# Cross-attention with the Q and output projections as three fp32r products, K and Q of one head group at a time, weight parts kept in DRAM, and the last output projections moved into the next pass

## The chip, the cores and the metric

The kernel runs on one core of one Trainium2 chip. The metric is the time of one execution in microseconds (us); lower is better. TensorE (PE) multiplies, with its weight loads shown as PEld; VectorE is DVE, ScalarE is ACT, GpSimd is POOL, and SyncE (SP) issues the DMAs.

## The reference

One decoder layer on x of shape (4, 256, 512): self-attention, cross-attention on a context of 1601 rows, and a feed-forward layer with 28 low-rank experts, each added to its input and normalised. The change is in the cross-attention (32 query heads of width 128 that share 8 K/V heads), cut here to what matters:

```python
def _L0_xattn_ref(query, kv, Wq, bq, Wkv, bkv, Wo, bo):
    B, L, _ = query.shape          # 4, 256
    Lk = kv.shape[1]               # 1601
    q = (query @ Wq + bq).reshape(B, L, NKV, G, HDIM)        # NKV = 8, G = 4, HDIM = 128
    k_, v_ = jnp.split(kv @ Wkv + bkv, 2, axis=-1)
    k = k_.reshape(B, Lk, NKV, HDIM)
    v = v_.reshape(B, Lk, NKV, HDIM)
    scores = jnp.einsum('blkgd,bmkd->bkglm', q, k) * scale
    attn = jax.nn.softmax(scores, axis=-1)
    o = jnp.einsum('bkglm,bmkd->blkgd', attn, v).reshape(B, L, NHEAD * HDIM)
    return o @ Wo + bo
```

## The kernel before

The four sequences (b = 0 to 3) follow one another. Each has a self-attention stage of four turns (m = 0 to 3, eight narrow heads each), then four cross-attention passes (p = 0 to 3), then the feed-forward layer. A pass handles two of the eight K/V heads (kv = 0, 1) and their eight query heads (n = 0 to 7).

A full-precision product of two fp32 matrices is made in most places from parts: each operand is kept as a high part in the format fp32r and a low part (the rest, in fp32r too), and three fp32r matmuls (high x high, high x low, low x high) are summed in PSUM. K, V, the scores and the weighted sum of V are done so. The Q projection (tiles `xt` and `stage`) and the output projection (`project`, tiles `ot` and `wob`) are plain fp32 matmuls; the trace shows two records for each of these.

A pass begins with 29 jobs in the order of the table `JOBS`: K of kv 0 (4 jobs), Q of its 4 heads, K of kv 1, Q of its heads, V (13 jobs). Each job is a run of matmuls into one of three rotating PSUM banks, then the high part by ACT, then the low part by DVE, which frees the bank (semaphore `freed`). Between jobs stand the scores of head 0, at the places that `S0_AT` gives: query rows 0 to 127 before one job, rows 128 to 255 before another. A block of scores is two units (half of the keys each) in the PSUM tile `sp4`, which holds just two units. DVE takes the row maxima of both units (`reduce_pair`), forms the exponent's bias `mb`, and ACT takes the exponentials (`exponentials`, into `pbuf`). The places at which DVE and ACT do this are bound to the table too:

```python
                        if j - 1 in S0_AT:
                            reduce_pair(0, S0_AT[j - 1], 0)
...
                        if j - 2 in S0_AT:
                            exponentials(0, S0_AT[j - 2], 0)
```

So DVE reads the maxima after the low part of the job behind the one that the scores stand ahead of, and ACT takes the exponentials after the high part one job later still. The wait ahead of a unit of scores, `pe.wait_ge(exp_ok, at(t, NU, u - 1))`, lets unit u start when unit u - 2 has been through the exponential.

Then the eight heads follow, in seven slots each. In a slot PE transposes two key tiles of `pbuf` (`turn_weights`), ACT and DVE split them into `ph` and `pl`, and PE multiplies the tiles of two slots back with V (`weigh`). Slots 0, 1 and 3 also hold the scores of the next head (`S_SLOT`), and the first slots' transposes wait for the first three exponentials of their own head. After a head ACT takes its sum out of PSUM, DVE multiplies it with the row reciprocals and POOL adds V's bias. The last head's slots 1 to 5 hold the output projections of heads 0 to 4 (`O_SLOT`); those of heads 5 to 7 close the pass, and DVE adds the result to `xres`.

All loads go through SP's single, ordered queue. One 1 MB tile `stage` holds in turn the context rows (one load of 800 KB in each self-attention turn), Wkv and Wq. POOL splits Wkv anew in each pass (`split_weights`) and the context's low part during self-attention; ACT makes the context's high part there, after heads 1, 3, 5 and 7. The output weights come in 256 KB loads into the four places of `wob`; heads 4 to 7 each wait until an earlier place has been used (`wo_used`).

Of the kernel before, what the change touches and what calls it, by code (L numbers as in the profile page):

```python
# [28 lines left out]
F32 = mybir.dt.float32  # L29
F32R = mybir.dt.float32r  # L30
# [32 lines left out]
PIECES = 4  # L63
# [5 lines left out]
NJ = len(JOBS)  # L69
RING = 3  # L70
# [5 lines left out]
assert NRING % RING == 0  # L76

SP_AT = ((112, 0, 400), (512, 400, 400), (1136, 800, 400), (1536, 1200, 402))
PAIR_AT = ((112, 0, 800), (1136, 800, 801))
S0_AT = {9: 0, 16: 1}  # L80
S_SLOT = {0: ((0, 0),), 1: ((0, 1),), 3: ((1, 0), (1, 1))}
EXP_SLOT = {2: 0, 5: 1}
O_SLOT = {1: 0, 2: 1, 3: 2, 4: 3, 5: 4}


def slot_at(n, s):

    return NJ + (8 * n - 1 if n else 0) + s + (1 if n and s >= 2 else 0)


def rden_at(n):

    return slot_at(n + 1, 1) + 1 if n + 1 < NHD else NRING - 1
# [12 lines left out]

def at(turn, per_turn, n):

    return turn * per_turn + (per_turn + n)


def build(nc, x, x_t, ctx_t, ws, wkv, wq, wo, bo_s, bo_x, wb, wga, wlb, rope, consts, out, nb=B):
    with ExitStack() as ctx:
# [11 lines left out]
        xt = sb("xt", [P, DC, S])  # L125
# [49 lines left out]
        kh = sb("kh", [P, 2, LKP], F32R)  # L175
        kl = sb("kl", [P, 2, LKP], F32R)
        vh = sb("vh", [P, KT, 256], F32R)
        vl = sb("vl", [P, KT, 256], F32R)
        qh = sb("qh", [P, 2, G * S], F32R)
        ql = sb("ql", [P, 2, G * S], F32R)  # L180
        wob = sb("wob", [P, 4, D])
        pbuf = sb("pbuf", [P, 2, TB, LKP])
        ph = sb("ph", [P, 3, 512], F32R)
        pl = sb("pl", [P, 3, 512], F32R)
        ot = sb("ot", [P, NHD, S])
# [5 lines left out]
        wqb = stage[:, :].rearrange("p (c n) -> p c n", c=DC)  # L191
# [12 lines left out]
        x_ld, xt_ld, rp_ld, f_ld, stage_ld, split, stored = (sem(n) for n in ("x_ld", "xt_ld", "rp_ld", "f_ld", "stage_ld", "split", "stored"))  # L204
        split_hi, split_lo, xr_ok, bias_ok, f_res = (sem(n) for n in ("split_hi", "split_lo", "xr_ok", "bias_ok", "f_res"))
        ln, ln_sd, xt_ps, xt_ok = (sem(n) for n in ("ln", "ln_sd", "xt_ps", "xt_ok"))
# [6 lines left out]
        wo_ld, wo_used = [sem(f"wo_ld{n}") for n in range(4)], sem("wo_used")  # L213
        job, job_hi, freed = sem("job"), sem("job_hi"), sem("freed")
        w_hi, sc_mm, mx_ok, mb_ok, exp_ok, rs_ok = (sem(n) for n in ("w_hi", "sc_mm", "mx_ok", "mb_ok", "exp_ok", "rs_ok"))
        tr_mm, hi_ok, pv_mm, rd_mm, oc_ok, ot_ok = (sem(n) for n in ("tr_mm", "hi_ok", "pv_mm", "rd_mm", "oc_ok", "ot_ok"))

        N_STAGE = 4 + NP
        N_CONST = 2 * 16
        N_LOAD = 4 + 3 * NP  # L220
# [8 lines left out]
        def _(sp):  # L229
            sp.dma_start(cst[:, :], consts).then_inc(c_ld, 16)  # L230
            sp.dma_start(box[:, :], bo_x).then_inc(c_ld, 16)
            for s_, n in ((x_ld, 32), (xt_ld, 16), (rp_ld, 16), (f_ld, 48), (stage_ld, 16 * N_LOAD),
                          (wq1_ld, 16), (wo1_ld, 16), *((s_, 32) for s_ in wo_ld), (stored, 16)):
                sp.sem_inc(s_, n)
# [7 lines left out]

            sp.dma_start(xt[:, :, :], x_t[0]).then_inc(xt_ld, 16)
            first_weights()
            sp.dma_start(xres[:, :, :], x[0]).then_inc(x_ld, 16)
            sp.dma_start(stage[:, :], wkv[0]).then_inc(stage_ld, 16)
            for b in range(nb):
                for m in range(NM - 1):
                    t = b * NM + m
                    sp.wait_ge(split, at(b, N_STAGE, 1) + m)  # L250
                    sp.dma_start(stage[:, 0:LK], ctx_t[b, m]).then_inc(stage_ld, 16)
                    sp.wait_ge(s_qkv, at(t, 5, 5))
                    sp.wait_ge(s_qkb, at(t, 2, 2))
                    sp.dma_start(wqkv[:, :], ws[m + 1, :, 0:W_QKV]).then_inc(wq1_ld, 16)
                    sp.wait_ge(s_y, at(t, 2, 2))
                    sp.dma_start(wos[:, :], ws[m + 1, :, W_QKV:W_QKV + D + 1]).then_inc(wo1_ld, 16)
                sp.wait_ge(split, at(b, N_STAGE, NM))
                sp.dma_start(stage[:, 0:LK], ctx_t[b, NM - 1]).then_inc(stage_ld, 16)
                sp.wait_ge(xt_ps, at(b, 4, 2))
                for p in range(NP):  # L260
                    t = b * NP + p
                    sp.wait_ge(split, at(b, N_STAGE, 5) + p)
                    sp.dma_start(wqb[:, :, :], wq[2 * p]).then_inc(stage_ld, 16)
                    sp.wait_ge(job, at(t, NJ, 8))
                    sp.dma_start(wqb[:, :, :], wq[2 * p + 1]).then_inc(stage_ld, 16)
                    sp.wait_ge(job, at(t, NJ, 16))
                    sp.dma_start(stage[:, :], wkv[p + 1]).then_inc(stage_ld, 16)
                    for n in range(NHD):
                        sp.wait_ge(wo_used, at(t, NHD, n - 3))
                        sp.dma_start(wob[:, n % 4, :], wo[NHD * p + n]).then_inc(wo_ld[n % 4], 16)  # L270
# [13 lines left out]
            for load, primed, in_sequence in ((x_ld, 32, 32), (xt_ld, 16, 16), (rp_ld, 16, 16), (wq1_ld, 16, 16 * NM),  # L284
                                              (wo1_ld, 16, 16 * NM), (stage_ld, 16 * N_LOAD, 16 * N_LOAD)):
                sp.wait_ge(load, primed + nb * in_sequence + (32 if load is x_ld else 16))
# [3 lines left out]
        def _(pool):  # L290
# [10 lines left out]
            pool.sem_inc(split, N_STAGE)  # L301
            pool.sem_inc(bias_ok, 2 * TB)
            pool.wait_ge(c_ld, N_CONST)
            pool.sem_inc(ot_ok, NHD)
            nc.gpsimd.memset(vx[:, :, :], 0.0).then_inc(s_vz, 1)
            wstage = stage[:, :].rearrange("p (c n) -> p c n", c=DC)

            def low_part(k, lo, hi, src, n):

                pool.wait_ge(split_hi, (n - 1) * PIECES + k + 1)  # L310
                part = nc.gpsimd.tensor_tensor(lo, src, hi, ALU.subtract)
                part.then_inc(split_lo, 1)
                if k == PIECES - 1:
                    pool.wait_ge(split_lo, n * PIECES)
                    pool.sem_inc(split, 1)

            def split_weights(n):

                for k in range(PIECES):
                    nc.gpsimd.tensor_copy(wkvh[:, k, :], wstage[:, k, :]).then_inc(w_hi, 1)  # L320
                for k in range(PIECES):
                    pool.wait_ge(w_hi, 2 * PIECES * n + k + 1)
                    nc.gpsimd.tensor_tensor(wkvl[:, k, :], wstage[:, k, :], wkvh[:, k, :], ALU.subtract).then_inc(w_hi, 1)
                pool.wait_ge(w_hi, 2 * PIECES * (n + 1))
# [30 lines left out]
        def _(act):  # L355
# [18 lines left out]
            for b in range(nb):  # L374
                act.wait_ge(s_vz, b + 1)
                for m in range(NM):
# [14 lines left out]
                    for h in range(HB + 2):  # L391
# [23 lines left out]
                copy_xt(b, 0)  # L415
                for p in range(NP):
# [540 lines left out]
```

## Time and profile before

| | |
|---|---|
| median of 3 runs | 3234.41 us (3234.31 to 3235.99) |
| the profiled execution | 3234.85 us, span 3233.1 us |
| PE busy | 3107.8 us (96%) |
| PEld busy | 2774.5 us (86%) |
| DVE busy | 1743.8 us (54%) |
| ACT busy | 1470.6 us (45%) |
| POOL busy | 337.0 us (10%) |
| mean granted TensorE clock | 0.990 |

The span is the time from the first to the last instruction of the profiled execution. Busy is the time in which an engine had work. The granted clock is the share of TensorE's full 2.4 GHz that the chip let it have.

### The profile page before, as it was taken

Reading aid. Unit: us, or ns where it says so; the run is one execution under the profiler, and the core shown is the slowest. Engines: PE = TensorE matmul, PEld = TensorE weight load, DVE = VectorE, ACT = ScalarE, POOL = GpSimd, SP = SyncE. Lnnn points to the kernel's source line nnn. Section 1 sums busy time; section 2 is a strip of 40 time slices with the busy share of each in tenths; the row PEclk is TensorE's granted clock in tenths of the full one; section 3 lists DMA queues with packets and bytes.
Section 4 is the critical chain, followed back from the end, with each engine's and each line's share of the span. In section 5 each row is a group of like instructions: output and inputs, shape, how many; then the busy total and the mean of one; then the engine's idle time right before and its main releaser. Section 6 shows DMA issues by size and latency. Waiting matters only on the chain.

```text
span 3233.1 us, 50967 instructions
## 1 busy us (share of the span) xinstructions
PE 3107.8 (96%) x19760; PEld 2774.5 (86%) x19760; DVE 1743.8 (54%) x3612; ACT 1470.6 (45%) x3368; POOL 337.0 (10%) x359
## 2 busy tenths in 40 slices
PE   7899999999899999999989999999998999999998
PEld 5798989897679898989768989898967898989895
DVE  5564645455546464646464646464646463646464
ACT  3453535444445353535444535353535453535353
POOL 2110101010111010101010101010101010101010
PEclk9999999999999999999999999999999999999999
DMA  3101010101210101010121010101012101010102
GB/s 108 50 27 40 27 40 27 35 31 59 87 40 27 40 27 40 27 40 27 66 80 65 2 51 16 40 27 40 27 66 80 66 1 66 1 66 1 52 15 78
DMA packets 38395, 137.92 MB, mean 43 GB/s; under 512 B 4240, under 2 KB 4368, under 8 KB 31376
## 3 DMA queue, kind: packets, MB, share of 16 engines
q1 hardware_dynamic: 38160, 134.67, 12.0%
q8 instruction: 161, 2.64, 0.3%
q14 instruction: 74, 0.61, 0.1%
HBM read 132.56 MB, written 2.10 MB: 42 GB/s over the span
## 4 chain that ended last, share of the span: by engine, by line
PE 77%; DVE 11%; issue 7%; ACT 4%; DMA 0%; POOL 0%; SPq 0%; DVEq 0%; ACTq 0%; POOLq 0%
PE bank L693 28%; PE sp L693 24%; PE dn L693 15%; PE bank L815 9%; DVE mneg L567 4%; ACT ph L462 2%; DVE ot L587 1%; DVE nmx L539 1%; PE sp L745 1%; ACT pbuf L424 1%; DVE mb L573 1%; DVE pl L615 1%; DVE qm L530 1%; ACT pn L397 1%; PE sp L699 0%
## 5 line engine op out<-in xcount | busy, mean ns | idle before, releaser
L615 DVE TENSOR_TENSOR pl<-bank,ph 128x512 fp32r<-128x512 f32 (+1 forms) x896 | 580.9, 649 | 516.4 <-ACT ph L462 501.1
L462 ACT ACTIVATE ph<-bank 128x512 fp32r<-128x512 f32 (+1 forms) x896 | 495.0, 567 | 699.1 <-PE bank L815 698.2
L693 PE MATMUL dn<-ph,vh 128*128 128x256 f32 (+1 forms) x1664 | 542.4, 326 | 0.0
L815 PE MATMUL bank<-cst,pbuf 128*128 128x128 f32 (+1 forms) x3328 | 512.1, 273 | 0.6
L567 DVE TENSOR_REDUCE mneg<-sp 128x1 f32<-128x800 f32 (+1 forms) x512 | 492.4, 985 | 24.1 <-PE sp L693 22.7
L424 ACT ACTIVATE pbuf<-sp,mb 128x800 f32<-128x800 f32 (+1 forms) x512 | 470.4, 927 | 53.4 <-DVE mb L573 53.4
L693 PE MATMUL dn<-ph,vl 128*128 128x256 f32 (+1 forms) x1664 | 464.9, 279 | 0.0
L693 PE MATMUL dn<-pl,vh 128*128 128x256 f32 (+1 forms) x1664 | 464.4, 279 | 0.0
L815 PEld LDWEIGHTS bank<-cst,pbuf 128*128 128x128 f32 (+1 forms) x3328 | 397.5, 140 | 75.6 <-issue 56.9
L693 PE MATMUL sp<-kh,qh 128*128 128x400 f32 (+1 forms) x1024 | 378.6, 370 | 13.0 <-ACT pbuf L424 3.7
L348 POOL TENSOR_SCALAR ot<-ot,cst 128x256 f32<-128x256 f32 x128 | 118.6, 926 | 2376.7 <-DVE ot L587 2376.7
L693 PE MATMUL sp<-kl,qh 128*128 128x400 f32 (+1 forms) x1024 | 353.1, 345 | 0.0
L693 PE MATMUL sp<-kh,ql 128*128 128x400 f32 (+1 forms) x1024 | 352.5, 344 | 0.0
L693 PEld LDWEIGHTS dn<-ph,vh 128*128 128x128 f32 (+1 forms) x1664 | 314.2, 189 | 4.0
L693 PEld LDWEIGHTS dn<-pl,vh 128*128 128x128 f32 (+1 forms) x1664 | 315.7, 190 | 0.0
L693 PEld LDWEIGHTS dn<-ph,vl 128*128 128x128 f32 (+1 forms) x1664 | 312.7, 188 | 0.0
L693 PE MATMUL sp<-wob,ot 128*128 128x512 f32 x512 | 235.3, 592 | 0.0
L693 PE MATMUL bank<-wkvh,ctxh 128*128 128x256 f32 (+1 forms) x832 | 235.0, 283 | 0.0
L693 PE MATMUL bank<-wkvh,ctxl 128*128 128x256 f32 (+1 forms) x832 | 234.5, 282 | 0.0
L693 PE MATMUL bank<-wkvl,ctxh 128*128 128x256 f32 (+1 forms) x832 | 232.3, 279 | 0.0
L693 PE MATMUL bank<-xt,stage 128*128 128x256 f32 x1024 | 226.2, 379 | 0.0
L693 PEld LDWEIGHTS sp<-kh,qh 128*128 128x128 f32 x1024 | 192.5, 188 | 36.0 <-ACT pbuf L424 35.5
(122 smaller groups left out, 4687.4 us busy)
## 6 DMA issues: line engine op xcount, KB each, us to landing
stage<-in_wq SPq DMA_DIRECT2D x32, 1024.0 KB, 4.8
wob<-in_wo SPq DMA_DIRECT2D x128, 256.0 KB, 4.6
stage<-in_wkv SPq DMA_DIRECT2D x17, 1024.0 KB, 4.8
wqkv<-in_ws SPq DMA_DIRECT2D x17, 769.0 KB, 4.3
stage<-in_ctx_t SPq DMA_DIRECT2D x16, 800.5 KB, 5.5
wos<-in_ws SPq DMA_DIRECT2D x17, 256.5 KB, 3.9
wbt<-in_wb SPq DMA_DIRECT2D x4, 1024.0 KB, 6.4
xt<-in_x_t SPq DMA_DIRECT2D x5, 512.0 KB, 3.2
```

Source lines behind the costliest of these rows:

```text
L348: nc.gpsimd.tensor_scalar(ot[:, n, :], ot[:, n, :], cst[:, 2 * p + C_BV + kv:2 * p + C_BV + kv + 1], None, ALU.add).then_inc(ot_ok, 1)
L397: nc.scalar.activation(pn[:, h % 3, a:z], s_bank[h % 3][:, a:z], ACT.Exp, bias=nmx[:, h % 3, qb:qb + 1], accum_out=sm[:, h % 3, qb:qb + 1] ...
L424: nc.scalar.activation(pbuf[:, n % 2, tb, key:key + w], spf[:, col:col + w], ACT.Exp, bias=mb[:, n % 2, tb:tb + 1], scale=XSCALE, accum_ou ...
L462: nc.scalar.activation(ph[0:rows, (t * NS + k) % 3, 0:cols], bank[slot_at(n, s) % RING][0:rows, 0:cols], ACT.Copy).then_inc(hi_ok, 1)
L530: nc.vector.tensor_scalar(qm[:, h % 2, :], qr[:, :], cst[:, C_HM + h:C_HM + h + 1], SSCALE, ALU.mult, ALU.mult).then_inc(s_qm, 1)
L539: nc.vector.tensor_reduce(nmx[:, h % 3, qb:qb + 1], s_bank[h % 3][:, a:z], AX.X, ALU.max, negate=True).then_inc(s_mx, 1)
L567: nc.vector.tensor_reduce(mneg[:, n % 2, tb, pair:pair + 1], spf[:, col:col + w], AX.X, ALU.max, negate=True).then_inc(mx_ok, 1)
L573: nc.vector.tensor_scalar(mb[:, n % 2, tb:tb + 1], mneg[:, n % 2, tb, 0:1], mneg[:, n % 2, tb, 1:2], XSCALE, ALU.min, ALU.mult).then_inc(m ...
L587: nc.vector.tensor_tensor(ot[:, n, :], bank[rden_at(n) % RING][:, 0:S], ot[:, n, :], ALU.mult).then_inc(freed, 1)
L615: nc.vector.tensor_tensor(pl[0:rows, (t * NS + k) % 3, 0:cols], bank[slot_at(n, s) % RING][0:rows, 0:cols], ph[0:rows, (t * NS + k) % 3, 0 ...
L693: return nc.tensor.matmul(dst, lhs, rhs, start=first, stop=final)
L815: last = nc.tensor.transpose(bank[at_ring % RING][0:w, col:col + P], pbuf[:, n % 2, tb, i * P:i * P + w], ident)
```

## The change

- Q and the output projections become three fp32r products each. `x` after the first normalisation is kept as `xh` (ACT) and `xl` (DVE); a head's output as `oh` and `ol`, for which POOL runs three instructions on `orw` in place of one on `ot`.
- The parts of Wkv, Wq and Wo are made once, during the first sequence, and written to DRAM (`wkv2`, `wq2`, `wo2`). A piece is 128x512: SP loads it into one of two places of `raw`, POOL writes its high part `hib` and its low part `lob`, SP stores both (256 KB each), and the next piece's split waits until both stores have landed. There are 80 pieces, 20 for each pass: those of pass 0 in the self-attention turns of sequence 0 (5 in a turn), those of pass p + 1 in pass p of sequence 0. There 9 pieces are queued on SP after the second load of Wq's parts, and 11 more after the first four loads of output weights and ahead of the load for head 4. POOL splits 3 pieces ahead of the bias of each of heads 0 to 5, and 2 ahead of that of head 6 (`HEAD_RAW`).
- Passes load the parts: `wkvx` (2 MB), `wx` (2 MB, twice a pass), and `wob`, now a view of `wx`, in loads of 512 KB.
- `kh`, `kl`, `qh`, `ql` hold one K/V head. The second one's 4 K jobs and 4 Q jobs move into slots of heads 2 to 4 (`JOB_SLOT`), and the scores of head 4 one or two slots later (`S_LATE`). 21 jobs remain at the start, in a new order, and `S0_AT` changes from `{9: 0, 16: 1}` to `{15: 0, 18: 1}`.
- The output projections of heads 5 to 7 run in the next pass ahead of job 3 (`TAIL_AT`), except after the last pass.
- The context comes in loads of 200 KB through the two places of `raw`, queued behind each turn's `wqkv` load.

The core of the diff:

```diff
-JOBS = [("K", 0, j) for j in range(4)] + [("Q", 0, g) for g in range(G)] \
-    + [("K", 1, j) for j in range(4)] + [("Q", 1, g) for g in range(G)] + [("V", 0, t) for t in range(KT)]
+JOBS = [("K", 0, j) for j in range(4)] + [("V", 0, t) for t in range(9)] + [("Q", 0, 0)] \
+    + [("V", 0, t) for t in range(9, KT)] + [("Q", 0, g) for g in range(1, G)] \
+    + [("K", 1, j) for j in range(4)] + [("Q", 1, g) for g in range(G)]
...
-S0_AT = {9: 0, 16: 1}
+S0_AT = {15: 0, 18: 1}
 S_SLOT = {0: ((0, 0),), 1: ((0, 1),), 3: ((1, 0), (1, 1))}
...
+SA_RAW = ["c", "w", "c", "w", "c", "w", "c", "w", "w"]
+HEAD_RAW = [3, 3, 3, 3, 3, 3, 2, 0]
...
+            def store_weight(r, p, k):
...
+                sp.wait_ge(w_hi, n + 1)
+                sp.dma_start(hi_to, hib[:, :].bitcast(F32)).then_inc(w_st, 16)
+                sp.wait_ge(raw_free, r + 1)
+                sp.dma_start(lo_to, lob[:, :].bitcast(F32)).then_inc(w_st, 16)
...
+                if b == 0:
+                    sp.wait_ge(w_st, 32 * KV_N)
+                    sp.dma_start(wkvx[:, :, :].bitcast(F32), wkv2[0]).then_inc(wkv_ld, 16)
...
+                    for n in range(4):
+                        sp.dma_start(wob[:, n, :, :].bitcast(F32), wo2[NHD * p + n]).then_inc(wo_ld[n], 16)
+                    fill_raw(prep[first:])
+                    for n in range(4, NHD):
                         sp.wait_ge(wo_used, at(t, NHD, n - 3))
-                        sp.dma_start(wob[:, n % 4, :], wo[NHD * p + n]).then_inc(wo_ld[n % 4], 16)
+                        sp.dma_start(wob[:, n % 4, :, :].bitcast(F32), wo2[NHD * p + n]).then_inc(wo_ld[n % 4], 16)
...
+            def split_weight(n, r):
+
+                pool.wait_ge(raw_ld[r % 2], 16 * (r // 2 + 1))
+                if n:
+                    pool.wait_ge(w_st, 32 * n)
+                nc.gpsimd.tensor_copy(hib[:, :], raw[:, r % 2, :]).then_inc(w_hi, 1)
+                pool.wait_ge(w_hi, n + 1)
+                nc.gpsimd.tensor_tensor(lob[:, :], raw[:, r % 2, :], hib[:, :], ALU.subtract).then_inc(raw_free, 1)
...
-                                last = mm(dst[:, 0:S], wqb[:, c, i * P:(i + 1) * P], xt[:, c, :], c == 0, c == DC - 1)
+                                mm(dst[:, 0:S], wqh[:, c, w], xh[:, c, :], c == 0, False)
+                                mm(dst[:, 0:S], wqh[:, c, w], xl[:, c, :], False, False)
+                                last = mm(dst[:, 0:S], wql[:, c, w], xh[:, c, :], False, c == DC - 1)
...
+                        mm(mx[:, tb, :], oh[:, n, rows], wob[:, n % 4, 0, :], n == 0, False)
+                        mm(mx[:, tb, :], ol[:, n, rows], wob[:, n % 4, 0, :], False, False)
+                        last = mm(mx[:, tb, :], oh[:, n, rows], wob[:, n % 4, 1, :], False, n == NHD - 1)
...
+                    for j in range(NJ0):
+                        if j == TAIL_AT and p:
+                            for n in range(len(O_SLOT), NHD):
+                                project(t - 1, n)
+                        if j in S0_AT:
+                            scores(0, S0_AT[j], 0)
+                            scores(0, S0_AT[j], 1)
+                        run_job(j)
```

DVE's order over the first jobs of a pass, before; `kl`, `ql`, `vl` are the low parts of K, Q and V jobs, `mneg` and `mb` belong to head 0's scores:

```order
L594 SCALAR_TENSOR_TENSOR kl<-bank,cst,kh 128x400 [waits job_hi] x3
L567 TENSOR_REDUCE mneg<-sp 128x1 [waits sc_mm] x2
L573 TENSOR_SCALAR mb<-mneg 128x1 [waits mx_ok]
L594 SCALAR_TENSOR_TENSOR kl<-bank,cst,kh 128x402 [waits job_hi]
L599 SCALAR_TENSOR_TENSOR ql<-bank,cst,qh 128x256 [waits job_hi] x4
L603 TENSOR_TENSOR vl<-bank,vh 128x256 [waits job_hi] x2
L567 TENSOR_REDUCE mneg<-sp 128x1 [waits sc_mm] x2
L573 TENSOR_SCALAR mb<-mneg 128x1 [waits mx_ok]
L603 TENSOR_TENSOR vl<-bank,vh 128x256 [waits job_hi] x10
L603 TENSOR_TENSOR vl<-bank,vh 65x256 [waits job_hi]
L615 TENSOR_TENSOR pl<-bank,ph 128x512 [waits hi_ok]
```

The same place on DVE now:

```order
L756 TENSOR_TENSOR vl<-bank,vh 128x256 [waits job_hi] x3
L716 TENSOR_REDUCE mneg<-sp 128x1 [waits sc_mm] x2
L722 TENSOR_SCALAR mb<-mneg 128x1 [waits mx_ok]
L756 TENSOR_TENSOR vl<-bank,vh 65x256 [waits job_hi]
L752 SCALAR_TENSOR_TENSOR ql<-bank,cst,qh 128x256 [waits job_hi] x2
L716 TENSOR_REDUCE mneg<-sp 128x1 [waits sc_mm] x2
L722 TENSOR_SCALAR mb<-mneg 128x1 [waits mx_ok]
L752 SCALAR_TENSOR_TENSOR ql<-bank,cst,qh 128x256 [waits job_hi]
L775 TENSOR_TENSOR pl<-bank,ph 128x512 [waits hi_ok]
```

Between the two pairs of maxima stood seven low parts (1 K, 4 Q, 2 V); now three do. Behind the second pair stood eleven low parts before the first slot's `pl`; now one does.

SP's queue over one pass of the first sequence, before:

```order
L263 DMA stage<-in_wq 128x2048 [waits split]
L265 DMA stage<-in_wq 128x2048 [waits job]
L267 DMA stage<-in_wkv 128x2048 [waits job]
L270 DMA wob<-in_wo 128x512 [waits wo_used] x8
```

The end of the same pass on SP now, where `raw` is loaded with a piece, and `hib` and `lob` are its stores ("..." leaves out more of the same):

```order
L390 DMA wx<-wo 128x1024 [waits w_st,job]
L390 DMA wx<-wo 128x1024 x3
L310 DMA raw<-in_wq 128x512 [waits raw_free] x2
L326 DMA wq<-hib 128x512 [waits w_hi]
L328 DMA wq<-lob 128x512 [waits raw_free]
...
L310 DMA raw<-in_wo 128x512 [waits raw_free]
L326 DMA wo<-hib 128x512 [waits w_hi]
L328 DMA wo<-lob 128x512 [waits raw_free]
L394 DMA wx<-wo 128x1024 [waits wo_used] x4
```

The loads for heads 4 to 7 (the last row) now stand behind the loads and stores of 11 pieces.

## Rows read from the trace of the kernel before

**Rows 1.** Windows: us, busy of PE, PEld, DVE, ACT, POOL, then PE's granted clock.

```profile
2062.06:2226.63 164.57, 163.74 (x1077) 150.23 (x1077) 88.36 (x159) 75.01 (x158) 14.66 (x16) 1.00 0.10 33
795.00:940.00 145.00, 125.72 (x660) 97.00 (x661) 80.34 (x266) 65.69 (x213) 20.84 (x20) 0.95 0.22 71
```

**Rows 2.** Timeline of PE, 2093 to 2103 us: start, duration, instruction.

```profile
2093.71 7.07 PE L693 MATMUL bank<-xt,stage 128*128 128x256 f32 x32
...
2100.43 0.54 PE L693 MATMUL sp<-kh,qh 128*128 128x400 f32 x1
2100.80 0.34 PE L693 MATMUL sp<-kh,ql 128*128 128x400 f32 x1
2100.98 0.34 PE L693 MATMUL sp<-kl,qh 128*128 128x400 f32 x1
...
2102.79 0.28 PE L693 MATMUL bank<-wkvh,ctxh 128*128 128x256 f32 x1
```

**Rows 3.** Chain that ended last, 2057 to 2131 us: start, duration, what.

```profile
2056.98 0.44 PE bank L815 x4
2057.42 0.72 PE dn L693 x6
2058.14 1.72 PE sp L693 x4
...
2062.06 5.15 PE sp L693 x12
...
2102.95 18.69 PE bank L693 x156
...
2122.12 0.61 ACT ph L462
```

**Rows 4.** Timelines of DVE and of ACT behind the scores of rows 2.

```profile
2106.58 1.88 DVE L567 TENSOR_REDUCE mneg<-sp 128x1 f32<-128x800 f32 x2
...
2108.75 0.93 ACT L424 ACTIVATE pbuf<-sp,mb 128x800 f32<-128x800 f32 x1 [1.12 <-DVE mb L573]
```

**Rows 5.** Groups of POOL's instructions: busy us, mean ns of one.

```profile
L348 POOL TENSOR_SCALAR ot<-ot,cst 128x256 f32<-128x256 f32 x128 | 118.6, 926 | 2376.7 <-DVE ot L587 2376.7
L323 POOL TENSOR_TENSOR wkvl<-stage,wkvh 128x512 fp32r<-128x512 f32 x68 | 85.6, 1293 | 0.0
L320 POOL CAST wkvh<-stage 128x512 fp32r<-128x512 f32 x68 | 39.6, 626 | 9.1 <-DMA stage<-in_wkv 9.1
```

**Rows 6.** DMA issues by kind: KB each, median us from issue to landing.

```profile
stage<-in_wkv SPq DMA_DIRECT2D x17, 1024.0 KB, 4.8
out<-xres SPq DMA_DIRECT2D x4, 512.0 KB, 2.6
bos<-in_bo_s SPq DMA_DIRECT2D x5, 256.0 KB, 5.2
box<-in_bo_x SPq DMA_DIRECT2D x1, 256.0 KB, 2.5
```

**Rows 7.** Chain that ended last: scores in slot 3 of a pass's head 4.

```profile
2013.20 2.48 PE sp L693 x12
```

**Rows 8.** Chain that ended last: PE's first jobs in sequence 0.

```profile
133.70 6.41 PE bank L693 x35
```

**Rows 9.** Timelines of ACT, SP and POOL in sequence 0's self-attention.

```profile
27.59 0.54 ACT L372 ACTIVATE ctxh<-stage 128x400 fp32r<-128x400 f32 x1 [5.52 <-DMA stage<-in_ctx_t]
...
53.01 0.33 SPq L254 DMA_DIRECT2D wqkv<-in_ws  x1
...
56.96 0.53 ACT L372 ACTIVATE ctxh<-stage 128x400 fp32r<-128x400 f32 x1
...
120.30 0.90 POOL L311 TENSOR_TENSOR ctxl<-stage,ctxh 128x400 fp32r<-128x400 f32 x1 [3.17 <-ACT ctxh L372]
```

**Rows 10.** Windows behind two normalisations, columns as in rows 1.

```profile
796.00:800.00 4.00, 2.92 (x11) 2.39 (x12) 0.70 (x2) 2.33 (x3) 0.00 (x0) 0.55 0.51 193
...
129.00:133.70 4.70, 1.24 (x10) 1.10 (x10) 3.39 (x9) 0.70 (x2) 0.00 (x0) 1.00 0.00 0
```

More of the change, by code:

```diff
@@ L75, with ring_uses, score_slots, exp_slots @@
 NRING = NJ + NS + NHD
-assert NRING % RING == 0
 SP_AT = ((112, 0, 400), (512, 400, 400), (1136, 800, 400), (1536, 1200, 402))
+PH, PL = 3, 3
 PAIR_AT = ((112, 0, 800), (1136, 800, 801))
-S0_AT = {9: 0, 16: 1}
+S0_AT = {15: 0, 18: 1}
 S_SLOT = {0: ((0, 0),), 1: ((0, 1),), 3: ((1, 0), (1, 1))}
+S_LATE = {2: ((0, 0),), 3: ((0, 1),), 5: ((1, 0), (1, 1))}
 EXP_SLOT = {2: 0, 5: 1}
+EXP_LATE = {4: 0, 6: 1}
 O_SLOT = {1: 0, 2: 1, 3: 2, 4: 3, 5: 4}
+def ring_uses():
+    at_ring = {("job", j): j for j in range(NJ0)}
+    for n in range(NHD):
+        for s in range(NSL):
+            at_ring["turn", n, s] = len(at_ring)
+            if s == 1 and n:
+                at_ring["rden", n - 1] = len(at_ring)
+            if (n, s) in JOB_SLOT:
+                at_ring["job", JOB_SLOT[n, s]] = len(at_ring)
+    at_ring["rden", NHD - 1] = len(at_ring)
+    assert len(at_ring) == NRING
+    return at_ring
+RING_AT = ring_uses()
+Q_JOB = {kv * G + g: JOBS.index(("Q", kv, g)) for kv in range(2) for g in range(G)}
 def slot_at(n, s):
-    return NJ + (8 * n - 1 if n else 0) + s + (1 if n and s >= 2 else 0)
+    return RING_AT["turn", n, s]
 def rden_at(n):
-    return slot_at(n + 1, 1) + 1 if n + 1 < NHD else NRING - 1
+    return RING_AT["rden", n]
+def score_slots(n):
+    return S_LATE if n == G - 1 else S_SLOT
+def exp_slots(n):
+    return EXP_LATE if n == G - 1 else EXP_SLOT
 def slot_keys(s):
@@ L245, in _ @@
             sp.dma_start(xres[:, :, :], x[0]).then_inc(x_ld, 16)
[L246 removed]
             for b in range(nb):
[L248 removed]
+                for m in range(NM):
                     t = b * NM + m
[L250 to L259, printed above, removed]
+                    if m + 1 < NM:
+                        sp.wait_ge(s_qkv, at(t, 5, 5))
+                        sp.wait_ge(s_qkb, at(t, 2, 2))
+                        sp.dma_start(wqkv[:, :], ws[m + 1, :, 0:W_QKV]).then_inc(wq1_ld, 16)
+                    uses, c, w = [], 0, 0
+                    for i, what in enumerate(SA_RAW if b == 0 else ["c"] * len(CTX_PIECES)):
+                        uses.append((raw_at(b, m, i), what, (b, m, c) if what == "c" else (0, m * (W_N // NM) + w)))
+                        c, w = c + (what == "c"), w + (what == "w")
+                    fill_raw(uses)
+                    if m + 1 < NM:
+                        sp.wait_ge(s_y, at(t, 2, 2))
+                        sp.dma_start(wos[:, :], ws[m + 1, :, W_QKV:W_QKV + D + 1]).then_inc(wo1_ld, 16)
@@ new lines, in _ @@
+                    prep = [(raw_in_pass(p, k), "w", (p + 1, k)) for k in range(W_N)] if b == 0 and p + 1 < NP else []
+                    first = sum(HEAD_RAW[0:3])
+                    fill_raw(prep[0:first])
+                    sp.wait_ge(job, at(t, NJ, JOBS.index(("K", 1, 3)) + 1))
+                    if prep:
+                        sp.wait_ge(w_st, 32 * (W_N * (p + 1) + KV_N))
+                    if t + 1 < nb * NP:
+                        sp.dma_start(wkvx[:, :, :].bitcast(F32), wkv2[(p + 1) % NP]).then_inc(wkv_ld, 16)
@@ L805, in _ @@
                         last.then_inc(job, 1)
+                    for j in range(NJ0):
+                        if j == TAIL_AT and p:
+                            for n in range(len(O_SLOT), NHD):
[4 more added lines that the diff above has]
+                        run_job(j)
                     def turn_weights(n, s):
```

340 lines of the change are left out of this document (208 added, 132 removed).

## The prediction

> **What bounds the kernel now.** I read the page's shares first, then windows over single passes, then the chain that ended last, then timelines at the places that the change touches. In a whole pass PE is busy 163.74 of 164.57 us at the full granted clock; in the stretch with self-attention it is busy 125.72 of 145.00 us, since there short steps of all engines wait for each other [rows 1]. Sixteen passes are 2633 of the 3233 us. So the reader is to see two things: in a pass each PE instruction saved is time saved, and each wait put in front of PE is time lost in full, because there is no slack behind it.
>
> **What the three products save.** Four fp32 Q jobs, 32 records, take from 2093.71 to 2100.43, 1.68 us a job [rows 2]. A V job is what a Q job becomes: 12 fp32r matmuls of 256 columns, 18.69 us for 156, so 0.120 each and 1.44 a job [rows 3]. The first fp32r scores matmul behind the fp32 ones takes 0.37 us to the next, where the next takes 0.18 [rows 2]; that 0.19 goes at two places in a pass. Q saves 8 x 0.24 + 2 x 0.19 = 2.3 us. An output projection takes 1.72 us, and three take 5.15 [rows 3]. No fp32r matmul of 512 columns is in the trace; 256 columns take 0.120 and 400 take 0.18, which carried on gives 0.23, so six take 1.38. Eight save 8 x 0.34 = 2.7. Bounds: no gain there if 512 columns took 0.286; 3.2 a pass at the 0.22 that scaling 400 columns down to their slope alone would allow. Together 5.0 us a pass, **-80 us** in 16.
>
> **Head 0's scores, the term that decides.** `sp4` holds two units, so the second block of scores waits for the first exponential of the first block. How long that takes can be read: the scores of rows 2 end at 2102.79. DVE makes the low parts of two more jobs first, then the maxima until 2108.46, then ACT's exponential ends at 2109.68 [rows 4]: 6.9 us after the scores. Before, PE had seven jobs to do between the blocks, so the wait was hidden. Now it has V tiles 10, 11 and 12, 3 x 1.44 = 4.3 us; the scores are behind jobs whose length gives DVE and ACT the same delays as in the row, so PE stands 6.9 - 4.3 = **2.6 us**. PE is in order, so everything behind it stands too, and nothing else can fill in.
>
> The second block has the same chain behind it. Before, 13 V jobs covered it. Now three Q jobs do (Q's evacuations are about 0.1 us longer than V's), then come head 0's transposes, which want the third exponential: **2.7 us** more. When they run, ACT still has the fourth exponential to do and takes the first slot's `ph` about 0.45 us later than it did behind the transposes before (2122.12, 0.61 us) [rows 3], and head 0's first slots hang on ACT and DVE. That is 5.75 us a pass, **+92 us** in 16, more than the three products save. Bounds: 0 if the exponential came within 4.3 us of the scores, for which nothing in the rows speaks; 120 if each of the two chains also lost 0.9 behind other evacuations.
>
> **K and Q of the second K/V head inside slots.** The jobs are the same and only move. They fall into slots of 1.2 us of PE's own work (0.44 + 0.72) [rows 3] with ACT and DVE half idle, and the 1.4 to 2.2 us that PE gets there is more time for ACT and DVE, not less. Head 4's scores stand two slots later, and their third exponential comes at about the moment when head 4's transposes want it: I count 0.2 us a pass. The projections moved behind K job 2 leave DVE's addition there with jobs to cover it: 0. At the end of a sequence nothing covers POOL's chain of three (0.93 before, now about 1.9 us [rows 5]) but two projections: 0.3 us. All **+4 us**; if the cover were gone, one late slot a pass would be 16 x 1.2 = 19.
>
> **The pieces inside the passes of sequence 0.** A cycle on POOL is a cast, 0.63, and a subtraction, 1.29 [rows 5], then the low part's store, then the next. Loads of 256 KB and 1 MB land in 2.5 and 4.8 us, so 0.8 us for each further 256 KB; the only store, 512 KB, lands in 2.6 [rows 6]. Stores of 256 KB lie between 1.9 and 2.6; I take 2.3, with 0.2 for handoffs: 4.4 us a cycle. POOL's three instructions for a head fit into the wait for the store.
>
> Let T be the end of the last Q job in slot 2 of head 4. SP then issues 2 MB of output weights, and the next raw piece behind it: 2.25 MB, landed at about T + 8.9. Eleven pieces: T + 8.9 + 10 x 4.4 + 2.0 = T + 54.9, and then SP gets to the load for head 4, 0.5 to issue and 4.0 behind the last store: T + 59.4. PE wants it at its fifth projection. Before, slot 2 of head 4 ended at 2013.20 - 1.16 [rows 7] and that projection began at 2058.14 [rows 3]: 46.1 us, less 4 x 0.34 for the shorter projections, T + 44.8. PE stands **14.6 us**, in passes 0, 1 and 2: **+44 us**. At 4.1 a cycle it is 34, at 4.8 56; and if the raw piece doesn't wait behind the 2 MB, 18 less. The first nine pieces end at about 46 us after the 21 first jobs and hold up only a load of 2 MB that is wanted much later: 0.
>
> The Trainium skill (DMA: Bandwidth & Descriptors, anatomy of one DMA) says that a DMA's semaphore waits for the receipt of its last write and that this can be surprisingly long when the target is HBM. The 2.6 us of the row for a store of 512 KB don't show it; by its formula, 2.0 us plus the bytes at 436 GB/s, a store of 256 KB takes 2.6, an estimate that would make the 44 us 54.
>
> **Self-attention and the start.** In sequence 0 the first context piece no longer waits for Wkv's split: ACT's wait of 5.52 us at 27.59 goes, **-5**. In other turns SP sends 200 KB behind the 769 KB of `wqkv`, issued at 53.01; by the slope it lands at 57.6, where ACT wanted it at 56.96 [rows 9]. That is 0.7 us in nearly every turn, partly absorbed, and in sequence 0 a little more, since context and weight pieces share two places: **+6** (0 to 15). At the end of the last turn the split of context part 2 starts at 120.30 [rows 9]. Following the pieces on POOL at 4.4 each, the fifth ends at 132.2, then SP sends the 2 MB of `wkvx`, behind a store: landed at 141.3. PE began K at 133.70 [rows 8]: **+7.6**. The second 2 MB behind it are wanted 20 us later.
>
> **The clock.** After PE's idle of some 4 us in a normalisation the granted clock reads 0.55 in the next 4 us, and after another of 3.5 us it stays 1.00 [rows 10]. The Trainium skill (TensorE: Matmul & The Clock Gate, what's actually happening) has the clock at 1.2 GHz after an idle stretch; the two rows agree only by halves. A loss is bounded by the row: about 4 us at half rate give away 1.7 to 2. For each of the 32 gaps of 2.6 us there is nothing to choose from but these two rows; I count a third of them, 11 x 1.7 = 18, and 8 for the four long waits: **+26** (0 to 65).
>
> **The sum.** -80 + 92 + 4 + 44 - 5 + 6 + 7.6 + 26 = +95 us. The profiled execution took 3234.85 us with a span of 3233.1; its median of runs is 3234.41, so 3329 us for either.
>
> **The rivals.**
> 1. *Stores are quick or the raw piece overtakes, so that the load for head 4 is there in time.* Speaks for it: the store of 512 KB in 2.6 us. Against: the single queue. -44 and -6 of clock: 3279 us.
> 2. *The score waits are not there* (the other side). It would need the first exponential within 4.3 us of its scores; it decides there, and the gaps' clock loss (18) goes with them. 3329 - 92 - 18 = 3219, faster by 0.5%; with rival 1 too, 3169. Against it: DVE's order, in which the maxima stand behind two low parts as before, and 6.9 us in the rows.
> 3. *Stores to DRAM are slow.* As a mechanism here: each of the 11 pieces holds POOL until the store's end, and then SP's load for head 4. The nearest slow row of 256 KB is 5.2 us, in a crowd [rows 6]: 2.9 more than taken, 32 a pass in three passes, 3329 + 96 = 3425. The receipt rule of the same page of the Trainium skill would speak for it.
> 4. *Both kinds of wait are half as long, and the clock holds*: -80 + 46 + 4 + 22 + 9 = +1, no change.
>
> **How the numbers follow.** The forecast 0.62, rival 1 0.17, rival 3 0.06, rival 2 0.11 (with both forms), rival 4 0.04. The likeliest is 3329. The forecast's own range is 3295 (no clock loss) to 3375 (the longer cycle and twice the clock loss); the range reaches down to rival 1 with little clock loss, 3258, and up to 3382, and leaves out rivals 2 and 3. Within 0.2%, 6 us, is about what a measurement of this kernel tells from no change. Slower: 0.62 + 0.17 + 0.06 = 0.85; same 0.04; faster 0.11.
>
> **What the profile after would show.** Right: in every pass two PE gaps of 2.6 us, one ahead of scores and one ahead of head 0's transposes, both put down to ACT's `pbuf`; `ot`'s successor projections at 1.4 us each; in passes 0 to 2 one gap of 10 to 18 us ahead of a projection, put down to a DMA into `wx`; a pass of later sequences of about 165.5 us plus clock. Wrong: no gap ahead of the scores would take 110 us off; a projection whose 512 columns take more than 0.23 each would add 4 us a pass for each 0.09; a cycle of pieces other than 4.4 us would move the long gap by ten times the difference.

## The result

The changed kernel takes 3372.3 us (median of 4 runs, 3368.44 to 3375.32) against 3234.47 (3234.31 to 3235.99): a ratio of 1.0419, interval [1.0404, 1.0434]. It is 4.2% slower, 138 us, where 95 were forecast. The profiled execution has a span of 3373.5 us, 140.4 more than before.

The page of the changed kernel: parts 1 and 4, then DMA issues (KB each, median us to landing).

```profile
span 3373.5 us, 53745 instructions
...
PE 3079.1 (91%) x20528; PEld 2855.3 (85%) x20528; DVE 1756.7 (52%) x3620; ACT 1468.3 (44%) x3368; POOL 508.5 (15%) x639
...
PE 71%; DVE 8%; issue 6%; DMA 5%; ACT 5%; POOL 4%; SPq 0%; POOLq 0%; DVEq 0%; ACTq 0%
...
wx<-wq SPq DMA_DIRECT2D x32, 2048.0 KB, 7.8
wx<-wo SPq DMA_DIRECT2D x128, 512.0 KB, 4.1
...
wq<-hib SPq DMA_DIRECT2D x32, 256.0 KB, 2.0
wq<-lob SPq DMA_DIRECT2D x32, 256.0 KB, 2.1
```

PE's busy time fell by 29 us, from 3107.8, although 768 more matmul records ran; the span rose by 140. So PE waits more. Its waits, each with the total, how often it came and the longest one:

```profile
PE sp L852 <- ACT pbuf L554: 60.0, 93, 2.9
PE bank L1000 <- ACT pbuf L554: 45.4, 16, 2.8
PE sp L852 <- DMA wx<-wo: 41.0, 3, 15.4
...
PE dn L852 <- ACT pt L533: 16.8, 11, 5.4
...
PE bank L852 <- DMA wkvx<-wkv: 9.1, 1, 9.1
...
PE bank L852 <- DVE kl L747: 5.6, 16, 0.4
```

The first two rows hold the waits on exponentials. In each of the 16 passes one wait of 2.7 to 2.9 us stands ahead of head 0's second block of scores and one of 2.8 us ahead of its transposes, 89.6 us together; the other 16 us of the first row are 77 short waits. The third row is the wait for head 4's output weights, the fourth is in self-attention, the fifth is the first K job. Where the 140 us lie, stage by stage, from the time of the first transposes behind each normalisation in the timeline of PE:

| us | before | after |
|---|---|---|
| sequence 0, up to the first transposes | 132.6 | 149.2 |
| sequence 0, its four passes | 663.7 | 739.9 |
| sequences 1, 2, 3, four passes each | 665.0, 665.0, 665.0 | 682.0, 678.7, 680.1 |
| feed-forward and self-attention between them | 137.0, 137.2, 137.1 | 137.0, 138.8, 137.6 |

The passes of sequences 1 to 3 cost 45.8 us more in 12 passes, 3.8 a pass. Sequence 0 costs 92.8 more.

How much of this PE waits, and how much it works longer, is told by its busy time (the third number of a row, leaving out the counts in brackets) and its granted clock (the eighth) over the four passes of a sequence: those of sequence 1 before, then of sequences 0 and 1 in the changed kernel, then of sequence 1 in run 5 below, which has the same matmuls and no such waits.

```profile
933.30:1598.30 665.00, 657.58 (x4312) 603.20 (x4312) 356.01 (x644) 304.00 (x633) 63.16 (x67) 1.00 0.11 37
149.20:889.00 739.80, 656.04 (x4504) 627.51 (x4504) 358.21 (x646) 303.62 (x633) 185.00 (x221) 0.94 0.37 129
1026.00:1708.10 682.10, 648.45 (x4505) 622.29 (x4505) 358.08 (x646) 303.59 (x633) 70.45 (x99) 0.98 0.18 64
938.10:1587.00 648.90, 635.35 (x4504) 610.10 (x4504) 356.00 (x646) 301.85 (x633) 70.50 (x99) 1.00 0.19 67
```

At the full clock the new kernel's four passes need 635 us of PE where the old one's need 658. In the changed kernel they take 13 us longer than that in sequence 1 and 22 in sequence 0, for the same matmuls at a lower granted clock.

One pass of sequence 2 shows how. The chain that ended last, with start, duration and what:

```profile
2045.23 0.42 DVE vl L756
2045.65 1.81 DVE mneg L716 x2
...
2047.48 0.23 DVE mb L722
...
2047.73 1.03 ACT pbuf L554 x2
2048.76 0.14 issue
2048.89 3.87 PE sp L852 x12
2052.76 2.89 PE bank L852 x24
...
2056.18 0.48 DVE ql L752
2056.66 1.81 DVE mneg L716 x2
...
2060.67 0.51 ACT ph L598
```

Before, this stretch of the chain was PE alone, from the scores straight into 18.69 us of jobs [rows 3]. Now it leaves PE twice, through DVE's maxima and ACT's exponentials. The scores also took 3.87 us for twelve matmuls where run 5 has 2.18: the granted clock over them reads 0.59, so these ran mostly at the lower clock level, 1.2 GHz. A window behind the next pass's second wait shows the granted clock at 0.57, with PE busy 6.96 of 7 us:

```profile
2227.00:2234.00 7.00, 6.96 (x30) 6.74 (x31) 3.35 (x4) 2.49 (x5) 0.00 (x0) 0.57 0.55 236
```

In pass 1 of sequence 0, the chain ahead of head 4's projection goes round the pieces:

```profile
503.37 2.10 DMA wo<-lob
...
505.60 0.61 POOL hib L444
...
506.29 1.26 POOL lob L446
507.55 0.91 POOL orw L474
...
511.71 1.99 DMA wo<-lob
...
515.79 0.32 SPq L328
...
516.16 4.07 DMA wx<-wo
...
520.28 2.92 PE sp L852 x6
```

The two stores shown land in 2.0 to 2.1 us, and then the next piece's cast begins (the one issued at 497.87 took 3.4). When the eleventh piece's store has been issued, the load of 512 KB goes out at 516.16 and lands 4.1 us later, and PE goes on after 15.4 us of nothing.

### The profile page after: what moved, and what is told of

Its sections match the earlier page's. It is cut to its first block, busy times and chain, and to the rows that moved or that the text cites. A ratio compares the mean times of both kernels' runs of the same rounds, so it can differ in the third digit from the quotient of the medians.

```text
span 3373.5 us, 53745 instructions
## 1 busy us (share of the span) xinstructions
PE 3079.1 (91%) x20528; PEld 2855.3 (85%) x20528; DVE 1756.7 (52%) x3620; ACT 1468.3 (44%) x3368; POOL 508.5 (15%) x639
## 4 chain that ended last, share of the span: by engine, by line
PE 71%; DVE 8%; issue 6%; DMA 5%; ACT 5%; POOL 4%; SPq 0%; POOLq 0%; DVEq 0%; ACTq 0%
PE bank L852 25%; PE sp L852 22%; PE dn L852 14%; PE bank L1000 9%; DVE mneg L716 4%; POOL lob L446 2%; ACT pbuf L554 1%; ACT ph L598 1%; DMA wo<-lob 1%; DMA raw<-in_wq 1%; DMA raw<-in_ctx_t 1%; POOL hib L444 1%; DVE orw L736 1%; DVE mb L722 1%; PE sp L904 1%
## 5 line engine op out<-in xcount | busy, mean ns | idle before, releaser
L1000 PE MATMUL bank<-cst,pbuf 128*128 128x128 f32 (+1 forms) x3328 | 521.0, 276 | 51.4 <-ACT pbuf L554 45.4
L474 POOL TENSOR_SCALAR orw<-orw,cst 128x256 f32<-128x256 f32 x128 | 118.2, 924 | 1998.7 <-DVE orw L736 1998.6
L852 PE MATMUL sp<-kl,qh 128*128 128x400 f32 (+1 forms) x1024 | 365.3, 357 | 0.0
L852 PE MATMUL sp<-kh,ql 128*128 128x400 f32 (+1 forms) x1024 | 364.7, 356 | 0.0
L852 PE MATMUL bank<-ctxh,wkvx 128*128 128x400 f32 (+1 forms) x1024 | 290.9, 351 | 9.1 <-DMA wkvx<-wkv 9.1
L852 PE MATMUL bank<-wkvx,ctxh 128*128 128x256 f32 (+1 forms) x1664 | 297.1, 280 | 0.0
L852 PEld LDWEIGHTS sp<-kh,qh 128*128 128x128 f32 x1024 | 202.2, 197 | 80.2 <-DVE vl L756 41.6
L852 PEld LDWEIGHTS bank<-wkvx,ctxh 128*128 128x128 f32 (+1 forms) x1664 | 255.0, 184 | 0.0
L852 PE MATMUL bank<-wkvx,ctxl 128*128 128x256 f32 (+1 forms) x832 | 234.7, 282 | 0.0
L747 DVE SCALAR_TENSOR_TENSOR kl<-bank,cst,kh 128x400 fp32r<-128x400 f32 (+1 forms) x128 | 81.2, 634 | 293.8 <-ACT kh L568 293.8
```

The source lines that it names most:

```text
L474: nc.gpsimd.tensor_scalar(orw[:, n % 2, :], orw[:, n % 2, :], bias, None, ALU.add).then_inc(oh_ok, 1)
L747: nc.vector.scalar_tensor_tensor(kl[:, a:a + n], src[:, 0:n], cst[:, 2 * p + C_BK + kv:2 * p + C_BK + kv + 1], kh[:, a:a + n], ALU.add, AL ...
L852: return nc.tensor.matmul(dst, lhs, rhs, start=first, stop=final)
L1000: last = nc.tensor.transpose(bank[at_ring % RING][0:w, col:col + P], pbuf[:, n % 2, tb, i * P:i * P + w], ident)
```

## The experiments

All are variants of the changed kernel but the last, which is one of the kernel before. Ratios are to the kernel before, run beside each variant; stage times are of the profiled executions.

**1. Head 0's scores moved, so that five jobs cover each chain** (`e1_both`).

```diff
-JOBS = [("K", 0, j) for j in range(4)] + [("V", 0, t) for t in range(9)] + [("Q", 0, 0)] \
-    + [("V", 0, t) for t in range(9, KT)] + [("Q", 0, g) for g in range(1, G)] \
+JOBS = [("K", 0, j) for j in range(4)] + [("V", 0, t) for t in range(5)] + [("Q", 0, 0)] \
+    + [("V", 0, t) for t in range(5, KT)] + [("Q", 0, g) for g in range(1, G)] \
...
-S0_AT = {15: 0, 18: 1}
+S0_AT = {11: 0, 16: 1}
```

> Only the order of the first 21 jobs changes: Q of head 0 stands behind V tile 4 in place of V tile 8, and head 0's scores stand ahead of jobs 11 and 16, so five jobs (7.2 us) cover each of the two chains of 6.9 us. Theory A (the two waits a pass for head 0's exponentials, and the half clock that follows them, are most of the loss): both gaps, 2.7 and 2.8 us in 16 passes, go (-89), the late first slot goes (-7), and the low clock in the passes goes with them (about -50): 3372 becomes 3215 to 3240, at or below the kernel before. Rival B (ACT and DVE can't keep up with the moved jobs, or the doubled DMA traffic slows PE, and the gaps only show it): the wait turns up elsewhere and the time stays above 3320. Rival C (waits alone, the clock has its own reasons): 3275.

Measured: 3248.7 us, ratio 1.0036 [1.0024, 1.0049], 124 us less than the changed kernel. PE's waits:

```profile
PE sp L852 <- DMA wx<-wo: 42.5, 3, 14.6
...
PE sp L852 <- ACT pbuf L554: 25.2, 80, 0.8
```

No wait on the exponentials is longer than 0.8 us, and the row ahead of the transposes is gone. The four passes of sequences 1 to 3 take 649.0, 648.8 and 650.3 us, 16 less than before the change. The mean granted clock is 0.979, where it was 0.966. Rival B falls: the two waits went and no long one took their place. Rival C, the waits alone, falls too, being 26 us higher: with the waits went 44 us of PE's busy time in the passes (2551 in place of 2596 us), at a higher granted clock. It came out 9 us above theory A's range, since the short waits on exponentials, of at most 0.8 us each, grew from 16 to 25 us where theory A had the late first slots, 7 us, go.

**2. Only the first wait covered** (`e1_first`): the same, with `S0_AT = {11: 0, 18: 1}`.

> The same order of jobs, but head 0's scores stand ahead of jobs 11 and 18: seven jobs cover the first chain, the second still has three. Theory A: the first gap of each pass goes (2.7 x 16 = 43) with about half of the clock loss (20 to 30), the second gap stays at 2.8 us: 3300 to 3310. Rival C (the clock doesn't follow the gaps): 3328. Rival B: no change, 3372.

Measured: 3308.7 us, ratio 1.022 [1.0203, 1.0237], 64 us less than the changed kernel, of which the gaps of 2.7 are 44. The one long wait on exponentials that is left is the one ahead of the transposes:

```profile
PE bank L1000 <- ACT pbuf L554: 45.5, 16, 2.8
```

The second gap costs the other 60 us, of which 45.5 are the wait. So the first costs about half more than it lasts, the second a third. The granted clock, 0.966, 0.971 and 0.979 with both, one and no gap a pass, goes the same way.

**3. Five of the 11 pieces ahead of the output weights' loads** (`e2_prep`).

```diff
+                    fill_raw(prep[first:first + 5])
                     sp.wait_ge(job, at(t, NJ, NJ))
...
-                    fill_raw(prep[first:])
+                    fill_raw(prep[first + 5:])
```

> Five of the 11 weight pieces that stand on SP behind the output weights' first four loads are taken ahead of them, where SP waits for the second K/V head's Q jobs; everything else as in the changed kernel. Theory A (the long gap ahead of head 4's projection in passes 0 to 2 is SP's queue of pieces): the three gaps, 12.6, 15.4 and 13.0 us, go, and some 12 us of low clock behind them: 3372 becomes about 3319. Without the clock's part 3331. Rival (the 2 MB of output weights or POOL's cycle alone is late, wherever the pieces stand): the gaps shrink by less than half, 3350.

Measured: 3330.9 us, ratio 1.0286 [1.0266, 1.0306], 41 us less. PE's waits for `wx<-wo` fall from 41.0 to 1.3 us in all, and sequence 0's four passes take 689.6 us in place of 739.9. The profiled execution gained 50 us there, 40 of waits and 9 of PE's busy time (646.8 in place of 656.0 us, at a clock of 0.98 in place of 0.94), and gave 8 back in stages that the edit doesn't touch (most of them are up to 3 us longer). So the queue of pieces is the long gap's cause, and some 9 us of low clock went with it, where 12 were expected.

**4. Context pieces and wkvx sent earlier in self-attention** (`e3_sa`): the first piece of a turn ahead of the wait for the projections, wkvx ahead of the last turn's pieces.

```diff
+                    start_raw(*uses[0])
                     if m + 1 < NM:
                         sp.wait_ge(s_qkv, at(t, 5, 5))
                         sp.wait_ge(s_qkb, at(t, 2, 2))
...
+                    if b == 0 and m == NM - 1:
+                        sp.wait_ge(w_st, 32 * KV_N)
+                        sp.dma_start(wkvx[:, :, :].bitcast(F32), wkv2[0]).then_inc(wkv_ld, 16)
```

> The first context piece of each self-attention turn is sent ahead of the wait for the turn's projections and so ahead of wqkv, and the 2 MB of wkvx go out ahead of the last turn's pieces in sequence 0. Theory A (in sequence 0 self-attention ACT waits for context pieces that land late behind wqkv, and PE waits 9.1 us for wkvx): ACT's waits of 4.4 and 5.7 us go to under 1, wkvx's wait goes: 20 us less, 3352. Rival (two places of raw shared with the weight pieces set the pace): only the 9 us go, 3363.

Measured: 3371.8 us (3365.02 to 3376.33), ratio 1.0415 [1.0397, 1.0434]: no change that can be told, so the rival's 3363 was missed as well as theory A's 3352. The wait for wkvx is gone, K begins at 152.5 in place of 159.6 us, and sequence 0's passes take 732.2 in place of 739.9. But the first stage takes 150.9, as long as ever, with 19.8 us of ACT's waits for context where there were 20.5; and sequence 2's passes took 5.2 us more, all of it PE's busy time, at a lower clock. The timelines of SP and of ACT in the second turn:

```profile
49.31 0.43 SPq L370 DMA_DIRECT2D wos<-in_ws  x1
49.78 0.45 SPq L310 DMA_DIRECT2D raw<-in_ctx_t  x1
50.33 0.38 SPq L366 DMA_DIRECT2D wqkv<-in_ws  x1
50.75 0.43 SPq L310 DMA_DIRECT2D raw<-in_wq  x1
...
56.10 0.54 ACT L502 ACTIVATE ctxh<-raw 128x400 fp32r<-128x400 f32 x1 [3.23 <-DMA raw<-in_ctx_t]
```

The context piece now goes out ahead of wqkv, at 49.78, and still lands 6.3 us later: theory A falls, the order of context and wqkv on the queue is not what makes it late. SP comes to it only when the store of the fifth weight piece of the turn before has been issued, at 48.94.

**5. All three edits** (`e4_all`).

> The three edits together: scores of head 0 ahead of jobs 11 and 16, five pieces moved ahead of the output weights' loads, wkvx and each turn's first context piece sent earlier. Theory A (what is left of the loss is the long gaps in passes 0 to 2 and sequence 0's self-attention): the three gaps of 14 us go with their low clock, four passes take 649 us in every sequence as they do in sequences 1 to 3 with the scores moved alone (665 before), and sequence 0's first stage stays 17 us longer: 3233 + 17 - 64 = 3186, and up to 3195. Rival (the stores to DRAM or the pieces on POOL hold sequence 0's passes up by themselves): sequence 0's four passes stay above 670 and the time above 3205.

Measured: 3195.6 us (3191.46 to 3205.91), ratio 0.9884 [0.9869, 0.99]: 1.2% faster than the kernel before, at the upper end of theory A's range, and faster than every other variant. The profiled span is 3189.6. Four passes take 650.1, 648.9, 647.6 and 650.3 us, so sequence 0's cost no more than the others: the rival falls, and the stores and the splits on POOL cost the passes nothing that shows (one wait of 2.1 us for `wx<-wo` is left). The first stage still takes 150.8. The chain of this kernel over the first jobs of a pass is PE alone again, with the three projections at its start:

```profile
1263.94 4.21 PE sp L854 x18
1268.15 12.16 PE bank L854 x96
1280.31 2.18 PE sp L854 x12
1282.49 7.10 PE bank L854 x60
1289.59 2.29 PE sp L854 x12
```

**6. Three weight pieces a self-attention turn in place of five** (`e5_light`), on top of run 5; the other eight of pass 0 are split inside it.

```diff
-SA_RAW = ["c", "w", "c", "w", "c", "w", "c", "w", "w"]
-HEAD_RAW = [3, 3, 3, 3, 3, 3, 2, 0]
+SA_RAW = ["c", "w", "c", "w", "c", "w", "c"]
+SA_W = 3
+HEAD_RAW = [[4, 4, 4, 4, 4, 4, 4, 0], [3, 3, 3, 3, 3, 3, 2, 0], [3, 3, 3, 3, 3, 3, 2, 0]]
```

> As the run with all three edits, but each self-attention turn of sequence 0 takes three weight pieces in place of five; the other eight are split in pass 0. Theory A (self-attention in sequence 0 is paced by the chain of context and weight pieces through the two places of raw, 36 us a turn where the kernel before has 27): the first stage falls from about 150 to 138 us, pass 0 doesn't get longer: 3175 to 3180. Rival (the loads themselves are slow there, crowded by wqkv): the first stage stays at 147 or more, no change of the total.

Measured: 3213.2 us, ratio 0.9926 [0.9913, 0.994], 18 us more than run 5. The first half came as forecast: the first stage takes 138.8 us in place of 150.8, so the pieces of the turns set its pace. The second half missed: sequence 0's passes take 684.5 in place of 650.1. PE's waits in pass 0 up to its last heads:

```profile
PE dn L866 <- ACT orw L604: 9.0, 1, 9.0
PE sp L866 <- DMA wx<-wo: 5.1, 1, 5.1
```

and over the whole kernel one more, of 13.8 us, on POOL's `ol`. With 28 pieces in the pass, POOL comes late to the heads' sums, and ACT can't empty `dn` into `orw`. POOL is late not only by its own work. Ahead of the wait of 13.8 us it stood three times, for 5.6 to 6.2 us, until a piece had been loaded, and such a piece stood on SP behind a head's output weights; the chain shows the last of them:

```profile
327.75 0.43 SPq L405
...
328.22 4.65 DMA raw<-in_wo
...
334.88 0.91 POOL orw L488
...
337.19 1.19 PE sp L866 x2
```

**7. The wait alone, in the kernel before** (`e6_gap`): `S0_AT = {16: 0, 19: 1}`, three V jobs between the two blocks of scores.

> The kernel before with one edit, head 0's scores ahead of jobs 16 and 19 in place of 9 and 16, so that three V jobs lie between the two blocks and ten behind. Theory A: one gap of 2.6 us a pass, 42 us in 16, and low clock behind a part of them, another 10 to 25: 3234 becomes 3286 to 3301. If the clock took nothing, 3276. Rival (the wait only costs in the new order of jobs): no change.

Measured: 3291.8 us, ratio 1.017 [1.0156, 1.0184], 55 us more than the kernel before beside it. Its waits:

```profile
PE sp L693 <- ACT pbuf L424: 47.7, 32, 2.9
```

3.7 of these us were there before, so the gap is 44 us, and the remaining 11 go with the clock (0.987 where it was 0.990; in the profiled executions PE's busy time in the passes is 14.6 us longer, 2643.4 in place of 2628.8). Four passes take 678.6 to 681.2 us. One edit of two numbers in the old kernel costs what forecast and trace say of one gap.

## Why the prediction held, point by point

The total came out inside the range, 45 us above the likeliest value. Term by term, from the profiled executions, in us:

| term | forecast | measured |
|---|---|---|
| three products | -80 | -88: PE's busy time in the 16 passes at nearly the full clock, run 5 against the kernel before (2540.5, 2628.8) |
| head 0's scores | +92 | +89.6: the 32 long waits |
| moved jobs; short waits | +4 | +16: what PE's idle time in the passes grew by beside the three long kinds of wait |
| pieces inside the passes | +44 | +41 |
| first K job | +7.6 | +9.1 |
| self-attention | -5 + 6 | +16.6 in sequence 0, +2.1 later |
| the clock | +26 | +55: PE's busy time in the passes, changed kernel against run 5 (2595.6, 2540.5), at a lower granted clock |

So the clock was forecast 29 us too low, self-attention 18, the short waits 12; the products gave 8 more, and head 0's and the output weights' waits were 3 smaller each. Part of the good total is luck, for the small misses offset. Two bounds of the range don't follow from its own terms either: without clock loss the sum gives 3303 and not 3295, and with the longer cycle and twice the clock loss 3367 and not 3375.

**Three products, -80 us.** The three projections that took 5.15 us [rows 3] take 4.21, 1.40 each; 1.38 had been carried on from the shorter matmuls. Twelve Q matmuls take 1.44 us, as V's. PE's work fell by 5.5 us a pass where 5.0 were forecast. But with every wait of head 0 covered (run 5) the passes are only 4.0 us shorter: 25 us of short waits on the exponentials and 5.6 on `kl` are left there, where there were 3.7, together 1.7 us a pass. That nothing small would come back was wrong.

**Head 0's scores, +92.** The step that decided: 2.7 and 2.8 us were forecast to a tenth (2.6 and 2.7), both where they were said to be and released by ACT's `pbuf`. 105 us in the waits' rows hold 89.6 of these two. Runs 1, 2 and 7 put it down to this: cover both and 124 us go, cover one and 64 go, open one in the old kernel and 55 come.

**Pieces inside the passes, +44.** The gaps are 12.6, 15.4 and 13.0 us, 41 in all, against 14.6 each. In pass 1 POOL's first and eleventh casts begin at 469.02 and 513.82: ten cycles of 4.5 us on average, where 4.4 was taken. In passes 0 and 2 they take 4.3, and there the gaps are shorter. The median store of 256 KB lands in 2.0 to 2.1 us, not 2.3, and a cycle is then 4.1 to 4.3 (`hib` at 505.60 and 513.82 above, two cycles, 8.2 apart); now and then one is over 5, as behind the store of 3.4 us. The Trainium skill (DMA: Bandwidth & Descriptors, Anatomy of one DMA — SWDGE (gpsimd) path) has a receipt that can make a store to HBM slow, and a formula, fitted on DMAs that GpSimd issues, by which 256 KB would take an estimated 2.6. SP's stores here, 2.0 to 2.1 at the median, don't show it. Rival 1 falls, rival 3 too.

**The first K job, +7.6.** The wait was 9.1 us.

**Self-attention, -5 and +6: the step that failed.** The first stage took 149.2 us against 132.6: +16.6, where about +1 was forecast. ACT's 5.5 us at the start did shrink, to 0.9. But I priced each turn's late context piece, 0.7 us, and of the two shared places only "a little more". ACT's waits for context over the first stage, in the changed kernel, before, and in run 6:

```profile
ACT ctxh L501 <- DMA raw<-in_ctx_t: 20.5, 9, 5.7
ACT ctxh L372 <- DMA stage<-in_ctx_t: 5.5, 1, 5.5
ACT ctxh L515 <- DMA raw<-in_ctx_t: 9.9, 8, 2.8
```

In fact a context piece waits for the one before, the one before for ACT and POOL, and behind the fourth come two weight pieces one after another. Run 6 shows it: with three weight pieces in place of five the stage falls by 12 us. That is more than the stage varies without any edit to it (144.5 to 149.8 us in the changed kernel and runs 1 to 3; 132.6 and 129.8 in the kernel before and run 7). In the stretches between, where there are no weight pieces, it costs 0 to 1.6 us more, as forecast. Run 4 shows that the queue's order was not it. What of the last 6 us is the crowd of loads stays open.

**The clock, +26: right in kind, too small.** In the passes of sequences 1 to 3 each costs 3.8 us more: -5.6 of PE's work, +5.6 for the two waits, +1.0 for short waits, and 2.8 that PE works longer at a lower clock. I had let a third of the gaps lower the clock. The windows of 4 us behind the 32 waits read 0.50 to 0.65 in 22 of them and 1.00 in ten. In run 2, with only the wait ahead of the transposes, 14 of 16 windows read 0.50 to 0.66, and PE's busy time in sequences 1 to 3 is 1.7 us a pass above run 1's. In run 7, with a wait of the same length ahead of the scores alone, it is 5 of 16, and PE's busy time is 0.9 us a pass above the kernel before; without the waits (runs 1 and 5) no such stretch stands there. So the waits lower the clock, and their length alone does not say how often; what decides it stays open. The Trainium skill (TensorE: Matmul & The Clock Gate, What's actually happening) has the clock at 1.2 GHz after an idle stretch. The window at 0.57 agrees, and the ten at 1.00 don't; in the trace before, one stop of some 4 us had been followed by 0.55 and one of 3.5 us by 1.00 [rows 10].

## What to carry to other kernels

A table that places a producer a few jobs ahead of its consumer holds a latency in it. Before moving its entries, read from the trace how long the whole chain takes (here 6.9 us: two low parts, two maxima, one exponential) and count what PE has to do in the meantime; one job moved and two numbers changed in such tables were worth 124 us here, more than the 88 that the faster products saved. When a loader's queue is ordered, ask of every item behind a slow series who waits for it. And a short gap in a TensorE that is otherwise full costs more than its length: here a quarter to a half more.

## What was not expected of the hardware

- In run 4 a load of 200 KB landed 6.3 us after its issue although only a load and a store of 256 KB each had been issued in the 2 us ahead of it: 1.0 MB were issued behind it within a microsecond. A single load of 256 KB took 2.5 [rows 6]. Loads issued together seem to land together; this was seen, not taken apart.
- Gaps of 2.7 to 2.9 us in an otherwise full PE are followed by the half clock, but not evenly: 5 of 16 ahead of scores (run 7, about 0.9 us each), 14 of 16 ahead of transposes (run 2, about 1.7 each).
- Stores of 256 KB to DRAM land in 2.0 to 2.1 us at the median, faster than loads of that size (2.9 to 4.4 in the same kernel, most of them with other loads under way).
